# Low part of the second half of each chunk's attention probabilities: made by VectorE instead of GpSimd

### What is the reference?

```
x = x + attn(layernorm(x))      # 4 x 1024 x 512; 16 heads of 32
x = x + ffn(layernorm(x))       # 512 -> 1408 -> 512

attn: q, k, v, u = split(x @ W_qkvu.T);  q, k = silu(q), silu(k)
      for each block of rows, with a state kv per head:
          o  = (q * q_decay) @ kv + ((q @ k.T) * diag_decay) @ v
          kv = block_decay * kv + (k * k_decay).T @ v
      o = u * o * rsqrt(mean(o*o) + eps);  return o @ W_out.T
ffn:  (silu(x @ gate.T * gate_s) * (x @ up.T * up_s)) @ down.T * down_s
```

### What was edited?

VectorE makes the low part of the second half in every chunk, right behind that of the first half. GpSimd's list keeps the state decays and the gates, and its function `p_low` goes.

```diff
             weigh(0, 0)
             weigh(0, 1)
             p_low(0, 0)
+            p_low(0, 1)
             look("gate0")
             for c in range(1, NT):
...
                 if c >= 2:
                     gated(c - 2)
                 p_low(c, 0)
+                p_low(c, 1)
                 if c == 1:
-                    p_low(c, 1)
                     low("up0")
                     look("up0")
...
-            def p_low(c):
-
-                pool.wait_ge(p_hi, 2 * c + 2)
-                sub(probs[1][:, 2:4].rearrange("p a g m -> p (a g m)"), p32[1],
-                    probs[0][:, 2:4].rearrange("p a g m -> p (a g m)")).then_inc(p_lo[1], 1)
...
-            for c in range(NT):
-                if c == NT - 1:
-                    gates(c - 1)
-                if c != 1:
-                    p_low(c)
-                if 1 <= c < NT - 1:
-                    gates(c - 1)
-                if c + 2 < NT:
-                    state_decay(c + 1)
+            state_decay(1)
+            gates(0)
+            state_decay(2)
+            gates(1)
+            gates(2)
```

### What did one profiled run look like?

How to read it: one execution, slowest core, us unless ns; L and a number is a source line. 1 busy time by engine, 2 the same in 40 slices (tenths; PEclk the granted TensorE clock), 3 DMA queues, 4 the chain that set the end, 5 groups by cost and what they waited for, 6 DMA issues and landing times.

```text
span 216.0 us, 3718 instructions; the slowest of 8 cores (211.4 to 216.0 us)
## 1 busy us (share of the span) xinstructions
PE 181.5 (84%) x1352; PEld 118.9 (55%) x1352; DVE 158.8 (74%) x364; ACT 130.3 (60%) x253; POOL 53.3 (25%) x65
## 2 busy tenths in 40 slices
PE   8858571989999999998959998777999959669992
PEld 8743330346544454577646556544798948426451
DVE  2668337476998259999999998999586956995045
ACT  2478179958589793978568576360889289500000
POOL 1041002129930442681877800000000000000000
PEclk9999997699999999999997999996799999979999
DMA  6999400500055658790171027402300000000005
GB/s 125 292 276 313 168 2 0 194 0 3 0 194 197 158 133 203 172 322 35 25 273 52 0 72 273 146 0 73 129 0 3 3 3 0 3 3 0 3 9 188
DMA packets 8582, 21.83 MB, mean 101 GB/s; under 512 B 1008, under 2 KB 4336, under 8 KB 7408
## 3 DMA queue, kind: packets, MB, share of 16 engines
q1 hardware_dynamic: 8560, 21.52, 32.0%
HBM read 17.32 MB, written 1.05 MB: 85 GB/s over the span
## 4 chain that ended last, share of the span: by engine, by line
DVE 37%; PE 25%; ACT 17%; issue 9%; POOL 6%; DMA 3%; SPq 1%; POOLq 0%; DVEq 0%; ACTq 0%
PE main L467 6%; DVE kvq_up L1068 5%; PE main L711 5%; DMA small<-small_in 3%; PE sc_ps L711 3%; DVE kd_region L1304 3%; ACT kvq_up L728 3%; ACT stacks L728 3%; PE main L560 2%; DVE low_max L1091 2%; PE sc_ps L560 2%; PE main L447 2%; ACT stacks L745 2%; DVE att_h L1134 2%; DVE att_h L1296 2%
## 5 line engine op out<-in xcount | busy, mean ns | idle before, releaser
L467 PE MATMUL main<-xto_region,kvq_up 128*128 128x512 f16 x84 | 18.4, 379 | 0.0
L560 PE MATMUL main<-pre_v,gate_region 128*128 128x256 f16 x88 | 14.1, 285 | 3.3 <-issue 2.3
L728 ACT ACTIVATE att_h<-kd_region 128x256 f16<-128x256 f32 x22 | 9.0, 411 | 10.7 <-DVE kd_region L1304 10.3
L745 ACT ACTIVATE kvq_up<-raw 128x512 bf16<-128x512 f32 (+2 forms) x14 | 11.2, 798 | 6.1 <-DMA raw<-w_k 6.1
L1068 DVE SCALAR_TENSOR_TENSOR kvq_up<-raw,w_scale,kvq_up 128x2048 f16<-128x2048 f32 (+2 forms) x7 | 11.6, 1681 | 3.7 <-ACT kvq_up L728 3.7
L1354 POOL TENSOR_TENSOR tmp<-kd_region,tmp 128x512 f16<-128x512 f32 x7 | 10.8, 1543 | 14.2 <-DVE xb L1021 8.4
L560 PE MATMUL main<-pre_v,kvq_up 128*128 128x256 f16 x88 | 14.1, 286 | 0.0
L560 PE MATMUL sc_ps<-pre_v,gate_region 128*128 128x256 f16 x88 | 14.1, 285 | 0.0
L711 PE MATMUL main<-stacks,att_h 128*128 128x512 f16 x44 | 11.7, 425 | 2.8 <-DVE att_h L1296 2.8
L560 PE MATMUL sc_ps<-pre_v,kvq_up 128*128 128x256 f16 x88 | 13.7, 279 | 0.0
L467 PEld LDWEIGHTS main<-xto_region,kvq_up 128*128 128x128 f16 x84 | 8.2, 99 | 9.4
(11 more groups left out here) (224 smaller groups left out, 462.9 us busy)
## 6 DMA issues: line engine op xcount, KB each, us to landing
raw<-w_gate SPq DMA_DIRECT2D x2, 1024.0 KB, 7.0
raw<-w_up SPq DMA_DIRECT2D x2, 1024.0 KB, 7.5
stacks<-tmp SPq DMA_DIRECT2D x12, 128.0 KB, 2.3
stacks<-gate_region SPq DMA_DIRECT2D x12, 128.0 KB, 2.3
xa<-x_pre SPq DMA_DIRECT2D x2, 512.0 KB, 7.5
raw<-w_v SPq DMA_DIRECT2D x2, 512.0 KB, 10.1
xb<-x_own SPq DMA_DIRECT2D x1, 1024.0 KB, 13.6
raw<-w_q SPq DMA_DIRECT2D x1, 1024.0 KB, 16.2
```

The source lines that it names most:

```text
L467: last = nc.tensor.matmul(ps[:], weight(m, s, c)[:, g * P:(g + 1) * P], a[w][:, c, :], start=(c == 0 and n == 0), stop=(c == DC - 1 and n ...
L560: last = nc.tensor.matmul(ps[:, i * HALF:(i + 1) * HALF], weight(m, w, c)[:, cc * P:(cc + 1) * P], x2t[part][:, cc, tok], start=(part == 0 ...
L728: copy = lambda dst, src, **k: nc.scalar.activation(dst, src, ACT.Copy, **k)
L745: last = nc.scalar.activation(flat[p][1][:, cols].bitcast(BF16), raw_of(n)[:, cols], ACT.Square, accum_out=ss[:, g, col:col + 1], scale=un ...
```

### How long did it take before?

| | us |
|---|---|
| median of 3 runs | 215.52 (214.62 to 216.16) |
| profiled execution, its own time | 217.81 |
| profiled execution, span of its slowest core | 216.0 |
| TensorE busy in it | 181.5 (84%) |
| VectorE busy | 158.8 (74%) |
| ScalarE busy | 130.3 (60%) |
| GpSimd busy | 53.3 (25%) |

### What did the forecast say?

The prediction took VectorE's nearly gapless list to be the bound: 2.9 us added, 0.30 and 1.8 back, +0.8 at the normalisation. With TensorE losing somewhat more, 215.5 + 1.2 = 216.7 us, between 215.0 and 218.3.

### Faster or slower?

Run time stayed within half a per cent, up by 0.48%.

| | before | after |
|---|---|---|
| median of 20 runs | 215.93 us (214.62 to 217.77) | 217.26 us (215.39 to 219.42) |
| ratio after / before | | 1.0048, 95% interval 1.0029 to 1.0068 |
| profiled execution, its own time | 217.81 us | 217.65 us |
| profiled execution, span of its slowest core | 216.0 us | 215.8 us |

The kernel became slower by 0.48%, which is 1.04 us of 215.93; its interval reaches from 0.6 to 1.5 us. The ratio compares the fast runs alone (two of the 20 runs after were in a slower state) and is not the quotient of the two medians, which is 1.0062. The two profiled executions show nothing of this in their spans: each is one execution, and the slowest core is core 5 in one and core 3 in the other. So the comparison needs a mark that is the same work on every core.

The account below looks back on a forecast made before the run.

Parts of the forecast that it names:

- What bounds the kernel there: Between 91 and 126 us VectorE runs almost without a gap; GpSimd is in the chain of waits, but VectorE can hardly move forward.
- Chunk 0 costs 1.14 us less 0.5: On VectorE ahead of chunk 3's weighing: the added subtraction costs 1.14 us, less 0.5 us of stretching in the first low part.
- Chunk 3 is weighed 1.75 us later: On VectorE: the subtractions added for chunks 0 and 2 delay chunk 3's weighing by about 1.75 us.
- 1.8 us come back from the gating of chunk 2: On VectorE: that gating took 2.54 us beside GpSimd's last subtraction, 0.74 elsewhere, so 1.8 us return.
- VectorE alone loses 0.8 us at the normalisation: On VectorE: 2.9 us added ahead of chunk 2's gating, 0.30 and 1.8 us back, leaving +0.8 us at the normalisation.
- TensorE 1.1 to 1.4 at the transposes behind it: On TensorE: the transposes of the normalised rows, at 129.65 us before, start 1.1 to 1.4 us later.
- the way to a faster end: Gap ahead of TensorE's later transposes swallows its delay, the 1.8 us count in full: about 213.7 us; faster by over 1%: 0.12.
- TensorE's delay starts at the transposes that need the gating of chunk 1: On TensorE: the transposes at 119.07 us need that gating, which comes 1.75 us later; the steps behind follow in fixed order.
- Most of it reaches the end: From the transposes of the normalised rows TensorE is dense, so most of its delay, 1.2 us, reaches the end.

### Why was the prediction right?

The main cause of the 0.48% is that VectorE, which has almost no gap between the chunks, got two subtractions more ahead of chunk 3: each pushes the rest of its list back by about 1.14 us. What follows calls "the mark" the start of TensorE's transposes of the normalised rows, the last step ahead of the feed-forward, timed from VectorE's first weighing: 38.5 us before, 39.7 after. With 128 instead of 1,024 columns in the added subtractions, and GpSimd relieved as by the change, the mark went to 37.8 us and the ratio from 1.0048 to 1.000 (0.9966 to 1.0033). With the low parts of chunks 0 and 2 alone moved to VectorE the whole loss was there (ratio 1.0052, mark 39.7 us); with that of chunk 3 alone there was none (1.000; 37.7 to 38.0 us).

- *What bounds the kernel there: VectorE's list, not GpSimd's chain.* Right. The profile's chain of waits runs through a low part and two gates on GpSimd. But with all three subtractions off GpSimd and only an eighth of their columns on VectorE, VectorE reached the gating of chunk 2 at 31.5 us after its first weighing on most cores, as before.
- *Chunk 0 costs 1.14 us less 0.5, because GpSimd's subtraction stretches the first low part.* The second half is wrong. That operation still took 1.73 us after the change. What it overlaps in both kernels is GpSimd's state decay, which ends at 94.1 us; the subtraction began at 94.66, over a microsecond after the operation's start. GpSimd's own rows in the trace of before would have told it. Chunk 0 cost its full 1.13 us.
- *Chunk 3 is weighed 1.75 us later.* Measured 1.95, by the time from the first weighing. The 0.5 above did not come; 0.33 came that was not foreseen, from an operation on ten columns that took 0.50 us beside GpSimd's subtraction for chunk 2 and 0.17 without it. That the sum came near is in part luck: the two misses nearly cancel.
- *1.8 us come back from the gating of chunk 2, which runs beside GpSimd's last subtraction.* Right: 2.54 us became 0.75, with the wait of 0.30 gone as well. The Trainium skill (SBUF — State Buffer, "Who interferes with whom" and "Summary: rules for kernel authors") says that a VectorE instruction with two inputs in SBUF and a GpSimd instruction that reads SBUF shut each other out, the later one until the earlier is done. The trace agrees: GpSimd's subtraction started at 122.50 us and the gating at 122.64, the subtraction ended at 124.62, and from there to the gating's end are 0.56 us.
- *VectorE alone loses 0.8 us at the normalisation, TensorE 1.1 to 1.4 at the transposes behind it.* The sizes are right: 0.83, and 1.1 to 1.5 on seven of eight cores. That the two differ is the part that matters: with chunk 3's low part given back to GpSimd, VectorE's normalisation came 0.7 us earlier and the transposes did not move (39.67 us). But the prediction gives no reason why TensorE should lose less than the 1.75 us of the gating. It came 1.94 us late to chunk 3's part and 1.17 to the mark, because two waits that stood there before are gone: 0.57 us for a copy on ScalarE, whose list stood 2.35 us behind GpSimd's last subtraction, and 0.20 for the normalised rows. That is part of what the prediction held for the way to a faster end, a gap that swallows TensorE's delay.
- *TensorE's delay starts at the transposes that need the gating of chunk 1.* Incomplete. With that gating 2.2 us earlier the mark stayed at 39.8 to 40.1. On four cores the transposes came 0.7 to 1.1 us earlier and TensorE then waited 0.62 us for the low part of chunk 3's first half, which stands behind the same two subtractions; on the other four TensorE was late itself.
- *Most of it reaches the end, so 1.2 us.* Right for the metric (1.04 by the ratio, 1.33 by the medians). How much of the mark's 1.2 us reaches the end of each core is less clear. With chunks 0 and 2 alone moved, the span averaged over all cores rose by 0.91 us against the kernel before (213.06 to 213.97) and that of the slowest core by 1.26. Against the same set of runs of the kernel before, which was taken later than those of the change, the changed kernel's rose by 0.43 (to 213.49) and 0.86 (214.40 to 215.26).

What stays open: the two kernels whose mark is 0.3 to 0.8 us earlier than before showed no shorter time (both 1.000, to about 0.3%). Averaged over the cores, the span fell by 0.63 us with chunk 3 alone and by 0.12 with the subtractions cut short. A gain of that size is near the edge of what the intervals can tell, and no run separates that from a give-back in the feed-forward.

### What carries over to other kernels?

Where one engine's list is nearly without gaps, work moved onto it costs its full start-to-start time (1.14 us here) for all that stands behind it, and work taken off another engine returns only where something collided with it or waited for it (1.8 us at one operation of VectorE's, 0.33 at another, 0.57 by way of ScalarE). Ask for each moved piece what stands behind it: the same subtraction was free in the last chunk, behind the operations that TensorE was waiting for, and cost its whole length on VectorE in the two chunks ahead. When a kernel's slowest core differs from one execution to the next, compare a stage on every core from one mark to another; here the stage was the same to 0.04 us on all eight cores in the profiled execution of the kernel before, while its time over 20 runs spread over 3.15 us.

### What did the runs show of the hardware?

Most of GpSimd's one-column gate steps take 0.18 to 0.34 us, but one of them took 1.93 us before (core 5), and two in a row took 1.75 and 1.12 after (core 3). Each of these ended just behind a subtraction of VectorE's: at 120.20 us, with the subtraction's end at 120.15, and at 122.16 and 123.38, with subtractions that end at 122.11 and 123.25. So a chain of ten tiny steps next to a busy VectorE lost several times a step's own length at a single one.

In these traces TensorE's granted clock falls to half, from 2.4 to 1.2 GHz, for pieces of 3 to 7 us at changing places; a group of matmuls that takes 0.60 us then takes 1.06. Core 6 in two stretches of the feed-forward, before and then after (PEclk is the granted clock):

```profile
core 6: us, PE busy (x) PEld busy (x) DVE busy (x) ACT busy (x) POOL busy (x), PEclk, DMA share, GB/s
...
138.00:144.00 6.00, 4.54 (x23) 2.93 (x24) 5.86 (x13) 5.08 (x8) 0.00 (x0) 0.72 0.10 40
...
147.00:153.00 6.00, 5.19 (x48) 4.46 (x47) 5.51 (x21) 3.01 (x9) 0.00 (x0) 1.00 0.62 179
```

```profile
core 6: us, PE busy (x) PEld busy (x) DVE busy (x) ACT busy (x) POOL busy (x), PEclk, DMA share, GB/s
...
138.00:144.00 6.00, 4.65 (x36) 3.30 (x35) 5.89 (x22) 4.01 (x7) 0.00 (x0) 1.00 0.33 123
...
147.00:153.00 6.00, 5.72 (x33) 3.63 (x34) 5.21 (x21) 1.60 (x4) 0.00 (x0) 0.72 0.29 98
```

Before, the fall followed a wait of 2.00 us that TensorE's transposes behind the gating of chunk 3 had; after, that wait was 1.34 us, and the clock fell only behind the next one, of 1.51. In the later stretch TensorE is closer to dense, and the time from those transposes to the products behind a later branch of the program, still in the feed-forward, grew from 33.6 to 34.7 us on this core. On other cores and in the other kernels the falls lie elsewhere again: from the same transposes to the end of the last product the cores need 68.8 to 72.5 us before and 67.5 to 71.2 after. Core 5 has both extremes: before, its mean granted clock from 145 to 174 us was 0.88 and it needed 72.5 us; after, it stayed at 1.00 from 136 to 209 us and needed 67.5. These two differ by 5 us, far more than the shift of about 1 us that the change makes ahead of the stage, and the slowest of eight cores is the metric. These are single executions; whether a shift ahead moves the falls, and whether that kept two of the experiments from becoming faster, was not tested.
